# Non-local block: the x blocks of the first theta projection all in SBUF, five strips in split fp32r, first outputs through other buffers, tile 99 scored earlier

### Which function is being tuned?

```python
def _proj(x, w, b):
    return jnp.einsum('bchw,oc->bohw', x, w) + b[None, :, None, None]
g_x = _proj(x, g_w, g_b).reshape(b, CI, n).transpose(0, 2, 1)
theta_x = _proj(x, theta_w, theta_b).reshape(b, CI, n).transpose(0, 2, 1)
phi_x = _proj(x, phi_w, phi_b).reshape(b, CI, n)
f = jnp.einsum('bnc,bcm->bnm', theta_x, phi_x)
f_div_C = jax.nn.softmax(f, axis=1)
y = jnp.einsum('bnm,bmc->bnc', f_div_C, g_x)
y = y.transpose(0, 2, 1).reshape(b, CI, h, w)
W_y = _proj(y, W_w, W_b)
return W_y + x
```

### What was edited?

- Image 0's 16 x blocks each have a place of their own: six in `stage`, eight over `scores[1]` (`early`), two over `probs_hi` (`late`). The first block comes as two halves, one of them on ScalarE's queue. The order of the small loads changes.
- Theta strips 3 to 7 of image 0 are made in split fp32r: ScalarE rounds each block to `block_hi`, GpSimd (even blocks) and VectorE (odd blocks) make the low part, and TensorE makes twelve fp32r products of 400 columns instead of four fp32 ones. At most one score step stands behind a theta strip from strip 2 on.
- The warm-up is six products of 128 columns instead of 512 + 384.
- Output strips 3 to 7 of image 0 use `y_pair`.
- Tile 99 is scored in the middle of the products of tile 97; its columns from 3072 on go to `tail_scores` over `stage`, its exponential is in two parts, its rounded columns 0 to 1023 go to `first_hi`; its first 1024 columns are one piece, and its low parts are all made by GpSimd.
- All residuals of image 1 have places of their own over theta, loaded after the last score. The last output strip signals each half.

```diff
-    WARM = (512, 384)
+    WARM = 6
...
+        SPLIT_FROM = 3
+        FIRST_SPLIT = 2 * SPLIT_FROM
+        SLOTS = N * 4 // BLOCK_BYTES - (BLOCKS - SECOND)
...
-        FINE = (0, LAST)
+        FINE = (0,)
         HALVES = ((0, BANK), (BANK, PAIR))
+        LAST_STEPS = ((0,), (1,), (2,), (3, 4), (5, 6))
...
             if U == LAST:
-                return HALVES + tuple((start(j), end(j)) for j in range(1, STEPS))
+                return tuple((start(steps[0]), end(steps[-1])) for steps in LAST_STEPS)
...
+        HEAD_BESIDE = 3
+        SIDE_FROM = 3
...
                 theta(0, j)
-                while strips_before_step(step) < j:
+                if step < HEAD_BESIDE and strips_before_step(step) <= j:
                     score(0, step)
                     step += 1
...
-            for T in range(TILES + 2, LAST + 1):
+            for T in range(TILES + 2, LAST):
                 period(T)
+            for j in range(3):
+                products(LAST - 2, j)
+                score(LAST, j)
+            invert(LAST - 1)
+            score(LAST, 3)
+            score(LAST, 4)
+            products(LAST - 2, 3)
+            score(LAST, 5)
+            score(LAST, 6)
+            close(LAST)
+            for j in range(4, STEPS):
+                products(LAST - 2, j)
             for j in range(STEPS):
-                if j == STEPS - 3:
+                if j == 3:
                     invert(LAST)
-                if j == STEPS - 2:
-                    low(LAST)
                 products(LAST - 1, j)
...
+        def output_of(b, j, o):
+            if b == 0 and j >= SIDE_FROM:
+                n = side_use(j, o)
+                return y_halves[n % 2], head_filled, head_drained, n
+            n = output_use(b, j, o)
+            return halves[n % 2], pair_filled, pair_drained, n
...
+            def load_last_residuals():
+                sp.wait_ge(pair_filled, use(LAST, STEPS - 1) + 1)
+                for j in range(STRIPS):
+                    sp.dma_start(residual[j][:, :, :], xf[B - 1, :, :, j * STRIP:(j + 1) * STRIP]
+                                 ).then_inc(residual_in[j], 16)
...
+            sp.dma_start(stage[:, 0, 1, :], xf[0, :, 1, 0:HALF]).then_inc(block_in[0], 16)
+            load_block(1)
+            load_block(2)
             sp.dma_start(w_phi[:, :, :], phi_wT.rearrange("(k p) c -> p k c", p=P)).then_inc(weights_in, 16)
+            load_block(3)
             sp.dma_start(w_g[:, :, :], g_wT.rearrange("(k p) c -> p k c", p=P)).then_inc(weights_in, 16)
...
+            def theta_split(j, into):
+                if j == SPLIT_FROM:
+                    pe.wait_ge(w_theta_ready, 1)
+                for h in range(2):
+                    i = 2 * j + h
+                    pe.wait_ge(block_hi_ready, i - FIRST_SPLIT + 1)
+                    for p, stationary in enumerate((w_theta_lo, w_theta_hi)):
+                        for k in range(KC):
+                            nc.tensor.matmul(into[:, h, :], stationary[:, k, :], block_hi_of(i)[:, k, :],
+                                             start=p == 0 and k == 0, stop=False)
+                for h, ready in enumerate((pool_block_ready, vector_block_ready)):
+                    pe.wait_ge(ready, j - SPLIT_FROM + 1)
+                    for k in range(KC):
+                        last = nc.tensor.matmul(into[:, h, :], w_theta_hi[:, k, :], block_lo_of(2 * j + h)[:, k, :],
+                                                start=False, stop=k == KC - 1)
+                return last
...
             def theta(b, j):
+                if b == 0 and SPLIT_FROM <= j + 1 < STRIPS:
+                    split(2 * j + 2)
+                    split(2 * j + 3)
...
+            def split(i):
+                act.wait_ge(block_in[i], 16)
+                if i - SLOTS >= FIRST_SPLIT:
+                    act.wait_ge(head_filled, (i - SLOTS) // 2 + 1)
+                nc.scalar.activation(block_hi_of(i), block_of(i), ACT.Copy).then_inc(block_hi_ready, 1)
...
+            def exponentiate_last():
+                act.wait_ge(max_ready, LAST + 1)
+                nc.scalar.activation(scores_part(LAST, 0, TAIL_HI), scores_part(LAST, 0, TAIL_HI), ACT.Exp,
+                                     bias=neg_max[LAST % 2][:, :],
+                                     accum_out=row_sum[LAST % 2][:, :]).then_inc(head_exp_done, 1)
+                round_hi(LAST, 0)
+                nc.scalar.activation(tail_scores[:, :], tail_scores[:, :], ACT.Exp, bias=neg_max[LAST % 2][:, :],
+                                     accum_out=last_sum[:, :]).then_inc(exp_done, 1)
...
                     if b == B - 1 and j == STRIPS - 1:
                         for h in range(2):
-                            nc.vector.scalar_tensor_tensor(out=columns[:, h, :], in0=halves[n % 2][:, h, :],
+                            dve.wait_ge(final_filled, 2 * o + h + 1)
+                            nc.vector.scalar_tensor_tensor(out=columns[:, h, :], in0=made[:, h, :],
```

More of the change, by code:

```diff
@@ L77, in build_non_local_block @@
         bias_g = sb("bias_g", [P, CI])
+        theta_hi_at = place[0]
         theta_hi = sb("theta_hi", [CI, N], f32r)
@@ L81, in build_non_local_block @@
         theta_lo = sb("theta_lo", [CI, N], f32r)
+        y_sum_at = place[0]
         y_sum = sb("y_sum", [CI, N])
@@ L86, in build_non_local_block @@
         probs_lo = [sb(f"probs_lo{i}", [P, N], f32r, over=scores_at[i]) for i in range(2)]
+        probs_hi_at = place[0]
         probs_hi = sb("probs_hi", [P, N], f32r)
+        stage_at = place[0]
         stage = sb("stage", [P, STAGES, KC, HALF])
@@ L97, in build_non_local_block @@
         tail_hi = sb("tail_hi", [P, N - TAIL_HI], f32r, over=tail_hi_at)
+        BLOCK_BYTES = KC * HALF * 4
+        SECOND = STAGES + N * 4 // BLOCK_BYTES
+        SPLIT_FROM = 3
+        FIRST_SPLIT = 2 * SPLIT_FROM
+        SLOTS = N * 4 // BLOCK_BYTES - (BLOCKS - SECOND)
+        assert STAGES <= FIRST_SPLIT and SECOND < BLOCKS
+        early = sb("early", [P, SECOND - STAGES, KC, HALF], f32, over=scores_at[1])
+        early_lo = sb("early_lo", [P, SECOND - STAGES, KC, HALF], f32r, over=scores_at[1])
+        late = sb("late", [P, BLOCKS - SECOND, KC, HALF], f32, over=probs_hi_at)
+        late_lo = sb("late_lo", [P, BLOCKS - SECOND, KC, HALF], f32r, over=probs_hi_at)
+        block_hi = sb("block_hi", [P, SLOTS, KC, HALF], f32r, over=probs_hi_at + (BLOCKS - SECOND) * BLOCK_BYTES)
+        w_theta_hi = sb("w_theta_hi", [P, KC, CI], f32r, over=y_sum_at + PAIR * 4)
+        w_theta_lo = sb("w_theta_lo", [P, KC, CI], f32r, over=y_sum_at + (PAIR + KC * CI) * 4)
+        tail_scores = sb("tail_scores", [P, N - TAIL_HI], f32, over=stage_at)
+        tail_lo = sb("tail_lo", [P, N - TAIL_HI], f32r, over=stage_at)
+        first_hi = sb("first_hi", [P, PAIR], f32r, over=stage_at + (N - TAIL_HI) * 4)
+        assert (N - TAIL_HI + PAIR) * 4 <= STAGES * BLOCK_BYTES
+        residual = [sb(f"residual{j}", [P, KC, STRIP], f32,
+                       over=(theta_lo_at if j < STRIPS // 2 else theta_hi_at) + j % (STRIPS // 2) * 2 * BLOCK_BYTES)
+                    for j in range(STRIPS)]
         phi_hi = [sb(f"phi_hi{i}", [CI, GCOLS], f32r) for i in range(2)]
@@ L125, in build_non_local_block @@
         stage_out = [sem(f"stage_out{i}") for i in range(STAGES)]
-        spare_in = [sem(f"spare_in{i}") for i in range(N // (KC * STRIP))]
-        spare_out = sem("spare_out")
+        first_in = sem("first_in")
+        block_in = [sem(f"block_in{i}") for i in range(BLOCKS)]
+        bias_g_in = sem("bias_g_in")
+        block_hi_ready = sem("block_hi_ready")
+        pool_block_ready = sem("pool_block_ready")
+        vector_block_ready = sem("vector_block_ready")
+        w_theta_hi_ready = sem("w_theta_hi_ready")
+        w_theta_ready = sem("w_theta_ready")
+        residual_in = [sem(f"residual_in{j}") for j in range(STRIPS)]
+        residual_out = sem("residual_out")
         pair_filled = sem("pair_filled")
@@ L137, in build_non_local_block @@
         exp_done = sem("exp_done")
+        head_exp_done = sem("head_exp_done")
+        tail_sum_ready = sem("tail_sum_ready")
         inv_ready = sem("inv_ready")
@@ L210, in probs_hi_of, with scores_part, probs_lo_of, block_of @@
                 return tail_hi[:, first - TAIL_HI:last - TAIL_HI]
+            if U == LAST and last <= PAIR:
+                return first_hi[:, first:last]
             return probs_hi[:, first:last]
+        def scores_part(U, first, last):
+            if U == LAST and first >= TAIL_HI:
+                return tail_scores[:, first - TAIL_HI:last - TAIL_HI]
+            return scores[U % 2][:, first:last]
+        def probs_lo_of(U, first, last):
+            if U == LAST and first >= TAIL_HI:
+                return tail_lo[:, first - TAIL_HI:last - TAIL_HI]
+            return probs_lo[U % 2][:, first:last]
+        def block_of(i):
```

(175 more changed lines are left out.)

50 lines of the change are left out of this document (36 added, 14 removed).

### Where does the old version spend its time?

The page is one execution under the profiler, slowest core; times in us unless marked ns, Lnnn a source line. Parts: engine busy times, 40 slices in busy tenths (PEclk is TensorE's granted clock), DMA queues, the critical chain, the costliest instruction groups (busy, mean ns, idle before and its releaser), DMA issues.

```text
span 1893.2 us, 23126 instructions
## 1 busy us (share of the span) xinstructions
PE 1880.9 (99%) x8616; PEld 1544.0 (82%) x8616; DVE 1647.0 (87%) x2479; ACT 1305.1 (69%) x876; POOL 1556.0 (82%) x534
## 2 busy tenths in 40 slices
PE   9999999999999999999999999999999999999998
PEld 5888888888888888888768888888888888888885
DVE  4888889889889889889678988988988988988987
ACT  3867777677677677677527767767767767767772
POOL 0989889889889889889628988988888888888884
PEclk9999999999999999999999999999999999999999
DMA  6000000000000000000460000000000000001006
GB/s 214 12 12 1 12 12 1 12 12 1 12 12 1 12 12 1 12 12 1 151 218 20 1 12 12 1 12 12 1 12 12 1 12 12 1 12 58 1 1 226
DMA packets 32399, 54.24 MB, mean 29 GB/s; under 512 B 2336, under 2 KB 24096, under 8 KB 32288
## 3 DMA queue, kind: packets, MB, share of 16 engines
q1 hardware_dynamic: 32000, 52.56, 8.6%
q10 hardware_dynamic: 288, 0.21, 0.0%
HBM read 39.65 MB, written 13.11 MB: 28 GB/s over the span
## 4 chain that ended last, share of the span: by engine, by line
PE 98%; DVE 1%; ACT 1%; DMA 0%; POOL 0%; SPq 0%; issue 0%; DVEq 0%
PE y_pair L501 45%; PE pair L501 44%; PE pair L536 2%; PE pair L520 2%; PE pair L516 2%; PE pair L594 1%; PE y_pair L594 1%; DMA stage<-in_x_dram 0%; ACT scores L660 0%; POOL probs_lo L750 0%; DVE y_sum L859 0%; ACT probs_hi L623 0%; DVE scores L848 0%; DVE probs_lo L834 0%; DVE stage L825 0%
## 5 line engine op out<-in xcount | busy, mean ns | idle before, releaser
L750 POOL TENSOR_TENSOR probs_lo<-scores,probs_hi 128x2048 fp32r<-128x2048 f32 (+3 forms) x401 | 1447.4, 3630 | 272.7 <-ACT probs_hi L623 272.6
L848 DVE TENSOR_SCALAR_CACHE_REDUCE scores<-pair 128x1024 f32<-128x1024 f32 (+1 forms) x696 | 771.9, 1109 | 80.7 <-PE pair L501 4.4
L859 DVE TENSOR_TENSOR y_sum<-y_pair,y_sum 128x1024 f32<-128x1024 f32 (+1 forms) x686 | 760.8, 1109 | 55.8 <-PE y_pair L501 5.2
L623 ACT ACTIVATE probs_hi<-scores 128x2048 fp32r<-128x2048 f32 (+3 forms) x403 | 612.4, 1522 | 262.5 <-PE y_pair L501 259.3
L660 ACT ACTIVATE scores<-scores,neg_max 128x6400 f32<-128x6400 f32 x100 | 565.9, 5659 | 88.4 <-DVE neg_max L867 88.4
L501 PE MATMUL y_pair<-probs_hi,g_lo 128*128 128x512 f32 (+1 forms) x1293 | 402.0, 386 | 2.3 <-DVE y_sum L859 1.7
L501 PE MATMUL pair<-theta_hi,phi_lo 128*128 128x512 f32 (+1 forms) x1293 | 398.2, 383 | 0.8 <-DVE scores L848 0.5
L501 PE MATMUL y_pair<-probs_lo,g_hi 128*128 128x512 f32 (+1 forms) x1300 | 398.7, 381 | 0.0
L501 PE MATMUL y_pair<-probs_hi,g_hi 128*128 128x512 f32 (+1 forms) x1293 | 396.0, 381 | 0.0
L501 PE MATMUL pair<-theta_lo,phi_hi 128*128 128x512 f32 (+1 forms) x1293 | 395.8, 381 | 0.0
L501 PE MATMUL pair<-theta_hi,phi_hi 128*128 128x512 f32 (+1 forms) x1293 | 395.6, 381 | 0.0
(11 more groups left out here) (59 smaller groups left out, 588.4 us busy)
## 6 DMA issues: line engine op xcount, KB each, us to landing
stage<-in_x_dram SPq DMA_DIRECT2D x56, 400.0 KB, 4.2
x_group<-in_x_dram SPq DMA_DIRECT2D x24, 512.0 KB, 3.6
out_dram<-stage SPq DMA_DIRECT2D x23, 400.0 KB, 3.2
spare<-in_x_dram SPq DMA_DIRECT2D x4, 800.0 KB, 7.0
out_dram<-spare SPq DMA_DIRECT2D x4, 800.0 KB, 4.6
x_group<-in_x_dram SPq DMA_DIRECT2D x1, 256.0 KB, 2.8
out_dram<-stage SPq DMA_DIRECT2D x1, 200.0 KB, 3.2
out_dram<-stage ACTq DMA_DIRECT2D x1, 200.0 KB, 2.9
```

The source lines that it names most:

```text
L623: nc.scalar.activation(probs_hi_of(U, first, last), scores[U % 2][:, first:last], ACT.Copy).then_inc(hi_ready, 1)
L750: nc.gpsimd.tensor_tensor(probs_lo[q][:, first:last], scores[q][:, first:last], probs_hi_of(U, first, last).bitcast(f32), ALU.subtract).th ...
L848: nc.vector.tensor_scalar(columns_of(scores[T % 2], j), made[:, 0:end(j) - start(j)], 0.0, None, ALU.add, ALU.max, accum_out=step_max[T % ...
L859: made = nc.vector.tensor_tensor(columns_of(y_sum, j), products_of, columns_of(y_sum, j), ALU.add)
```

### How long did it take before?

| | before |
|---|---|
| time, median of 3 (range) | 1895.68 us (1895.14 to 1896.40) |
| the profiled execution: its time, its span | 1895.12 us, 1893.2 us |
| TensorE busy | 1880.9 us (99%) |
| VectorE busy | 1647.0 us (87%) |
| GpSimd busy | 1556.0 us (82%) |
| ScalarE busy | 1305.1 us (69%) |
| granted clock of TensorE, mean | 1.0 of full speed |
| TensorE waits, theta strips for x blocks | 2.3 us in 3 waits |
| TensorE waits, warm products for the memset | 1.5 us in 1 |
| TensorE waits, products for `y_sum` | 1.7 us in 1 |
| TensorE waits, output strips for `stage` | 0.7 us in 1 |

### Did it help?

About level: a run takes 0.13% less time than it did.

The changed kernel takes 1893.45 us (median of 20 runs, 1891.27 to 1895.17); the kernel before, beside it, 1895.63 us (1895.05 to 1896.40). The ratio is 0.9987, with a 95% interval of 0.9981 to 0.9993: about 2.2 us faster, where 8.6 were forecast. The spread is new: 3.9 us against 1.4. The runs list their mean granted clock of TensorE. The six with 1.000 took 1891.27 to 1892.49 us (median 1891.89). The fourteen with 0.999 have a median of 1893.83 us: one took 1891.83, the other thirteen 1893.42 to 1895.17. So the times fall into two groups with nothing between 1892.49 and 1893.42 us. The mean clock alone is a weak sign, as it also counts the last microseconds, in which TensorE has finished (0.56 from 1890 us on in the profiled execution).

The account below looks back on a forecast made before the run. The prediction took TensorE to bound the kernel, busy for 1880.9 of 1893.2 us. Its terms, 5.3 (start) + 2.3 (middle) + 1.0 (end) = 8.6 us, gave 1887.1 us, between 1884 and 1891 us.

Parts of the forecast that it names:

- the start: Image 0's theta strips: x blocks with own places, an earlier first strip and split fp32r strips save 5.3 us.
- the end: Tile 99 and the last output: 0.4 us from scoring tile 99 earlier, 0.6 us from splitting the last addition; 1.0 us.
- the middle: Image 0's outputs: five strips leave the two buffers shared with scores for idle product buffers; 2.8 us summed, 2.3 counted.
- the x blocks on chip and the half block on ScalarE's queue: Start: waits for x blocks, 2.3 us, should go; the half block lets the first strip begin about 1 us earlier.
- the split strips: Start: five theta strips in split fp32r take about 2.15 us each instead of 2.70, giving 2.7 us; 0.7 given back.
- The chain of roundings: Start: ScalarE's roundings take 2.8 us a strip against 2.15 of TensorE where no score stands between; 0.7 us given back.
- the gain counted for the outputs in the idle product buffers: Image 0's outputs: 1.2 plus about four times 0.4, 2.8 us, through the idle product buffers; 2.3 counted.
- GpSimd, not TensorE's order, would hold tile 99 back: End: most of the 1.72 us wait before tile 99's products turns into one for GpSimd, leaving a gain of 0.4 us.
- Signalling the last output by halves: End: the last addition is split from its product, worth 0.6 us.
- The way to slower: Serial roundings in five strips and tile 99's GpSimd pieces, with the middle's gain, give 1899 us; slower had chance 0.02.
- a serial rounding chain: Slower case, theta strips: ScalarE, VectorE or GpSimd, then TensorE run serially in five strips, 1.5 us a strip.
- GpSimd's whole pieces: Slower case, end: tile 99's whole first pieces on GpSimd cost 3 us more.

Follow-up runs that it names:

- the four kernels that have this start: The changed kernel (1893.45 us) and it with stores of 64 columns (1889.44 us), ten filler matmuls (1891.97 us), or image 0's outputs back in score buffers (1892.73 us).

### Why was the prediction wrong?

**The main cause.** The change was forecast to take 8.6 us off three stretches: 5.3 at the start, 2.3 at the change of images, 1.0 at the end. In the traces they gave 2.9, -1.8 and -0.3 us, and by the medians the kernel became 2.2 us faster. The largest miss is in the middle, where the kernel runs into its transfers. Image 0's eight output strips have room for three strips in `stage`; strip j + 3 needs its residual, that needs a free stage, and that needs the store of strip j. With outputs moved off the score buffers, TensorE got 2.8 us further ahead (5.68 instead of 2.92 us), and the ring of stores and loads could not follow: a residual load was issued every 3.0 us, about 6 us for a strip, while TensorE, once the stores were cut short, needed 4.75 us (963.65 to 982.65 us for four strips). VectorE's additions waited for loads (2.55 us once), the first product of tile 50, which shares its buffers with these outputs, waited 2.47 us for VectorE, and after that TensorE ran at a granted clock of 0.50 for some 3.4 us, which cost 1.86 us more. With the stores of image 0 cut to 64 of 400 columns both went and the kernel took 1889.4 us instead of 1893.5; with the wait filled by useless matmuls only the clock came back and it took 1892.0. What paces the ring is open: it moved 268 GB/s in the mean, as before, and its transfers stand in one queue, in which finished stores waited for earlier ones to land. No run parted the two.

The Trainium skill (TensorE: Matmul & The Clock Gate, Part 1: The HAM clock gate) describes a gate that passes either all or half of the clock's pulses by how busy the array has been. The trace agrees on the two levels: 1.00 and 0.50 of full speed, 2.4 and 1.2 GHz.

**The start, forecast at 5.3 us, measured 2.9** (1.9 to 3.3 in the traces of the four kernels that have this start). One term was mis-sized, the other nearly right.
- That the x blocks on chip and the half block on ScalarE's queue would give 2.3 + 1 us: by theta strip 2 they gave 0.55 (14.15 to 13.60 us in the chains), and the wait of 0.6 us ahead of strip 3 went as well, 1.2 us in all. The waits for x did not all go: TensorE started at 3.95 instead of 5.00 us, but it waited for the other half of the first block until 5.64 and for the second block until 7.30 us, and strip 0 was ready for ScalarE at 8.95 instead of 8.10 us. Besides, the small loads put behind x blocks came late: `bias_phi` landed at 10.44 us, and by that path alone the next product could not start before 11.73 us. That the later blocks slowed the second one and the small loads is argued from the two traces and was not run by itself.
- That the split strips would give 2.7 - 0.7 us: the twelve products cost 2.18 us (2.15 forecast) against 2.69. The chain of roundings is exposed at strip 7, where the two low parts are made at the same time: VectorE's took 2.05 us instead of 0.98. Strips 6 and 7 took 5.24 us together (27.12 to 32.36) instead of 4.36, 0.9 us late. That leaves the five strips with about 1.8 us (2.93 - 0.55 - 0.62), against 2.0 forecast; the shortfall is in the first term.

**The middle, forecast at +2.3 us, measured -1.8.** The step that failed is the gain counted for the outputs in the idle product buffers (2.8 us by the sum, 2.3 counted), with nothing set against it for the transfers. As a price of the buffers it was good: with the stores cut short the lead grew in this stretch from 2.96 to 5.51 us (991.21 against 985.70 at tile 50's first product), 2.55 us. What it left out is what else sets the pace of the outputs: the ring of stores and residual loads took 2.5 us back by the wait and 1.9 us by the clock behind it. The page before had the sign: its memory traffic was 151 and 218 GB/s in the two slices of the image change, where the steady slices have 1 to 12, and stores took 3.2 us in the median over the run, 4.9 in that stretch.

**The end, forecast at +1.0 us, measured -0.3.** That GpSimd, not TensorE's order, would hold tile 99 back was the wrong releaser: its first low piece and g's were there by 1855.4 us, and tile 99's products started at 1857.18 us, after VectorE's addition. The wait went over to VectorE's additions instead. Three more product steps now stand in a row without scores, ten in all; six of them took 9.07 us where six at full rate take 8.2, and stops of 0.8 and 1.0 us stand behind the short last steps (256 columns) of tiles 97 and 98. The lead fell from 1.11 to 0.46 us. Signalling the last output by halves gave 0.3 to 0.5 us (0.6 forecast). Whether scoring tile 99 in the old order would win this 0.6 us back was not run.

**The way to slower** that was named was a serial rounding chain, 1.5 us for each of five strips, and GpSimd's whole pieces, 3 us. The chain showed only at strips 6 and 7, for 0.9 us in all, and GpSimd's pieces held nothing up. A transfer ring behind a faster TensorE was not among the possibilities.

### What carries over to other kernels?

When a stretch of TensorE is sped up, count the bytes that must pass in it and the length of every ring of buffers through which they pass: a gain of 2.8 us in the output strips was taken back because each strip's residual waits for a store three strips earlier. Look too at what stands behind such a wait in the same queue. A wait of TensorE can have a second price: here 2.5 us of idling were followed by some 3.4 us at half clock, which cost 1.9 us. Filling the wait with work that needs nothing gave back the clock but not the wait. And where a buffer is shared with a late consumer, the late one now sets the first use of the next stage.

### What did the runs show of the hardware?

- The fall of the clock behind one wait of 2.47 us came about 1 us after TensorE had taken up work again (988.2 to 989), and lasted until about 992.6 us. These times are of one execution. The 20 runs make two groups of times 1.9 us apart, 13 in the slower one, all of them with a mean clock of 0.999. With the wait filled all ten runs had 1.0 and lay within 1891.51 to 1892.75 us. Waits of 1.51 us (at 9.57 us) and 1.72 us (at 1857.64 us) in the kernel before left the clock at 1.00 in the windows around them.
- VectorE's subtraction of two SBUF operands of 128x800 takes 0.98 us alone, and 1.44, 1.77 or 2.05 us when it starts while GpSimd's own subtraction (1.92 us) runs. Each is within 0.14 us of the rest of GpSimd's instruction plus 0.98: for the last, 28.91 + 1.92 - 29.62 + 0.98 = 2.19. The Trainium skill (SBUF — State Buffer, SBUF: two separate sides) says that the port pair which the two engines share is a lock held for the whole instruction, and that the other engine waits; the trace agrees with it, with these numbers. The wait shows as a longer instruction, not as idle time.
- Starting earlier did not end earlier: TensorE began theta strip 0 at 3.95 us instead of 5.00, and ScalarE could round it at 8.95 instead of 8.10, as the halves of the first x block and the second block held TensorE until 5.64 and 7.30 us. The products' own rows show 0.49 us of this; the weight loads (PEld) show waits of 1.19 and 1.17 us.
